# Groups of 768 nodes in place of 640 in the message stage and the finish of a graph network

### What is the reference?

```
h  = relu(layernorm(x));  x1 = x + mean over edges of h[src], by dst
h  = relu(layernorm(x1))
node    = mlp(h, W_node);  edge = mlp(edge_attr, W_edge)
message = mlp(concat(h[src], h[dst], edge), W_msg)
out = x1 + segment_sum(message, dst) + node
mlp(a, W) = gamma * (r - mean(r)) / sqrt(var(r) + eps) + beta,  r = relu(a @ W + b), statistics over all rows
```

### What does the change do?

A group becomes 768 nodes and edges: eight bins of 96 nodes, six tiles of 128 edges. There are then 66 groups in place of 79. Each bin still loads 128 rows. To make room in SBUF, y has one buffer in place of two, and the squares lie in memory shared with earlier stages. SyncE issues the load of y behind the bin loads of the group after next, and only after the last y was added; VectorE adds q before it finishes the gathered rows and scales y. Five edge products stay in `ps_f`; the sixth goes to unused columns of the first bank of `ps_q`, and VectorE adds them in two instructions. The finish has two PSUM banks per group and three such pairs in place of six banks.

```diff
-GE = 5 * P
+GE = 6 * P
-BIN = 80
-BINS = N // BIN
+BIN = 96
+BINS = -(-N // BIN)
...
-        y = sb("y", [P, 2, WP2, C])
-        sq, acc = sb("sq", [P, HALF, C]), sb("acc", [P, HALF, C])
+        y = sb("y", [P, WP2, C])
+        sq, acc = v.squares, sb("acc", [P, HALF, C])
...
-                def load_q_y(i, u):
+                def load_q(i, u):
...
-                    sp_wait(y_done, g - 1)
+
+                def load_y(i, u):
+                    g = number(i, u)
+                    sp_wait(y_done, g)
...
                         if exists(*at(i, u, 1)):
-                            load_q_y(*at(i, u, 1))
+                            load_q(*at(i, u, 1))
                         if exists(*at(i, u, LEAD2 - 1)):
                             edge_loads(*at(i, u, LEAD2))
                         if exists(*at(i, u, 2)):
                             load_rows(*at(i, u, 2))
+                        if exists(*at(i, u, 1)):
+                            load_y(*at(i, u, 1))
...
-                    rows = got[:, u % R, :, 0:C]
-                    dve.tensor_tensor(rows, rows, ps_f[:, 0:WP2 * C].rearrange("p (k c) -> p k c", k=WP2), ALU.add).then_inc(rows_ready, 1)
+                    rows, rest = got[:, u % R, 0:FIRST, 0:C], got[:, u % R, FIRST:WP2, 0:C]
+                    dve.tensor_tensor(rows, rows, ps_f[:, 0:FIRST * C].rearrange("p (k c) -> p k c", k=FIRST), ALU.add)
+                    dve.tensor_tensor(rest, rest, ps_q[:, EXTRA:EXTRA + (WP2 - FIRST) * C].rearrange("p (k c) -> p k c", c=C), ALU.add
+                                      ).then_inc(rows_ready, 1)
...
+                        add_q(i, u, 0)
                         if exists(*at(i, u, LEAD2 - 1)):
                             finish_rows(*at(i, u, LEAD2 - 1))
-                        scale_y(i, u)
-                        add_q(i, u, 0)
                         if not is_first(i, u):
                             accumulate(*at(i, u, -1), 1)
+                        scale_y(i, u)
                         add_y(i, u)
...
-                        m = pe.matmul(ps_f[:, k * C:k * C + WIDE], ef[:, k * P:(k + 1) * P], v.w_ef[:, :], start=True, stop=True)
+                        if k < FIRST:
+                            m = pe.matmul(ps_f[:, k * C:k * C + WIDE], ef[:, k * P:(k + 1) * P], v.w_ef[:, :], start=True, stop=True)
+                        else:
+                            c = EXTRA + (k - FIRST) * C
+                            m = pe.matmul(ps_q[:, c:c + C], ef[:, k * P:(k + 1) * P], v.w_ef[:, 0:C], start=True, stop=True)
...
-        ps_o = st.enter_context(nc.psum_tensor("ps_ofin", [P, BANKS * 512], F32))
+        ps_o = st.enter_context(nc.psum_tensor("ps_ofin", [P, BANKS * 2 * 512], F32))
```

More of the change, by code:

```diff
@@ L111, in program @@
         rows4 = keep("rows4", [P, 4 * C])
-        shared = keep("shared", [P, NODE_GROUPS * 3 * W])
-        kept = shared[:, :].rearrange("p (g k) -> p g k", k=3 * W)
+        shared = keep("shared", [P, 2 * EDGE_GROUPS * T + HALF * C])
+        kept = shared[:, 0:NODE_GROUPS * 3 * W].rearrange("p (g k) -> p g k", k=3 * W)
         tiles = EDGE_GROUPS * T
         src3, dst_f = shared[:, 0:tiles].bitcast(I32), shared[:, tiles:2 * tiles]
+        squares = shared[:, 2 * tiles:2 * tiles + HALF * C].rearrange("p (w c) -> p w c", c=C)
         grams = keep("grams", [C, 2, A1])
@@ L128, in program @@
         v.ea_n = ea_t
-        v.s_sum = s_sum
+        v.s_sum, v.squares = s_sum, squares
         v.bin_starts, v.src3, v.dst_f = bin_starts, src3, dst_f
@@ L586, in _ @@
                 assert n[0] == 13
[L588 to L591, removed]
+                link(dve.tensor_scalar(t1, dg, 5, None, shr))
+                link(dve.tensor_scalar(t1, t1, 683, None, ALU.mult))
+                dve.tensor_scalar(hi, t1, 16, None, shr)
+                link(dve.tensor_scalar(lo, t1, 11, LO - 1, shr, band))
                 dve.tensor_copy(hif, hi)
@@ L1630, in message_phase @@
     STEPS = GROUPS // U
-    assert GROUPS == STEPS * U + 1
+    assert GROUPS == STEPS * U
     NB1 = BIN + 1
@@ L1637, in message_phase @@
     NODES = A1
-    HW = BW * NB1 + A1 - NB1
+    HW = BW * NB1
+    FIRST = 5
+    EXTRA = HALF * C + WIDE - C
+    assert NODES == NB1 and FIRST * C + WIDE - C <= 512 and EXTRA + (WP2 - FIRST) * C <= 512
     with ExitStack() as st:
@@ L1665, in message_phase @@
         gathered, rows_stored = ([sem(f"{n}{r}") for r in range(R)] for n in ("gathered", "rows_stored"))
-        q_in, y_in = ([sem(f"{n}{u}") for u in range(2)] for n in ("q_in", "y_in"))
+        q_in = [sem(f"q_in{u}") for u in range(2)]
+        y_in = sem("y_in")
         s_stored = sem("s_stored")
@@ L1693, in pipe @@
                 body(i)
-            for i in range(STEPS - 2, STEPS + 1):
+            for i in range(STEPS - 2, STEPS):
                 body(i)
-        def groups(i):
-            return range(1 if is_last(i, STEPS + 1) else U)
         def is_first(i, u):
@@ L1704, in is_end @@
         def is_end(i, u):
-            return is_last(i, STEPS + 1)
+            return is_last(i, STEPS) and u == U - 1
         with nc.Block() as block:
@@ L1725, in load_q_y @@
                                  ).then_inc(q_in[u % 2], 16)
-                    sp_wait(y_done, g - 1)
+                def load_y(i, u):
+                    g = number(i, u)
+                    sp_wait(y_done, g)
                     k = NWIN - WP2 * (GROUPS - 1) if is_end(i, u) else WP2
-                    sp.dma_start(y[:, u % 2, 0:k, :], v.pqy_tab[bass.ds(g * GE, k * P), 2 * C:3 * C].rearrange("(w p) c -> p w c", p=P)
-                                 ).then_inc(y_in[u % 2], 16)
+                    sp.dma_start(y[:, 0:k, :], v.pqy_tab[bass.ds(g * GE, k * P), 2 * C:3 * C].rearrange("(w p) c -> p w c", p=P)
+                                 ).then_inc(y_in, 16)
                 def load_rows(i, u):
@@ L1738, in load_rows @@
                     if not exists(*need):
-                        need = (STEPS, 0)
+                        need = (STEPS - 1, U - 1)
                     for a in (at(*need, -d) for d in range(R)):
@@ L1757, in _ @@
                     if u == LEAD2 - 2:
-                        load_q_y(0, 0)
+                        load_q(0, 0)
+                        load_y(0, 0)
                         load_rows(0, 0)
@@ L1762, in step @@
                 def step(i):
-                    for u in groups(i):
+                    for u in range(U):
                         if exists(*at(i, u, 1)):
-                            load_q_y(*at(i, u, 1))
+                            load_q(*at(i, u, 1))
                         if exists(*at(i, u, LEAD2 - 1)):
@@ L1848, in scale_y @@
                     k = NWIN - WP2 * (GROUPS - 1) if is_end(i, u) else WP2
-                    wait(dve, y_in[u % 2], 16 * (times(i, u, 2) + 1))
-                    dve.tensor_tensor(y[:, u % 2, 0:k, :], y[:, u % 2, 0:k, :], v.rows4[:, 0:C].unsqueeze(1).to_broadcast([P, k, C]),
+                    wait(dve, y_in, 16 * (number(i, u) + 1))
+                    dve.tensor_tensor(y[:, 0:k, :], y[:, 0:k, :], v.rows4[:, 0:C].unsqueeze(1).to_broadcast([P, k, C]),
                                       ALU.mult).then_inc(y_scaled, 1)
@@ L1857, in add_y @@
                     wait(dve, y_scaled, g + 1)
-                    dve.tensor_tensor(x1, x1, y[:, u % 2, 0:k, :].rearrange("p w c -> p (w c)"), ALU.add).then_inc(y_done, 1)
+                    dve.tensor_tensor(x1, x1, y[:, 0:k, :].rearrange("p w c -> p (w c)"), ALU.add).then_inc(y_done, 1)
                 for u in range(LEAD2 - 1):
@@ L1882, in _ @@
                 pipe(dve, step)
-                accumulate(STEPS, 0, 1)
+                accumulate(STEPS - 1, U - 1, 1)
                 dve.wait_ge(acc_done, 2 * GROUPS)
@@ L1964, in _ @@
                 pipe(pe, step)
-                aggregate(STEPS, 0, 1)
+                aggregate(STEPS - 1, U - 1, 1)
                 pe.wait_ge(tail, 1)
@@ L2047, in _ @@
                 pipe(act, step)
-                take_sums(STEPS, 0, 1)
-                store_sums(STEPS, 0)
-                square(STEPS, 0, 1)
+                take_sums(STEPS - 1, U - 1, 1)
+                store_sums(STEPS - 1, U - 1)
+                square(STEPS - 1, U - 1, 1)
                 act.wait_ge(s_stored, 16 * GROUPS)
@@ L2059, in finish_phase @@
     STEPS = GROUPS // U
-    BANKS = 6
+    BANKS = 3
+    PER = WP2 // 2
+    assert GROUPS == STEPS * U and PER * C + P - C <= 512
     FW = P
@@ L2081, in pipe, with is_end, windows, bank @@
             body(0)
-            with engine.Fori(1, STEPS) as i:
+            with engine.Fori(1, STEPS - 1) as i:
                 body(i)
[L2084 to L2090, removed]
+            body(STEPS - 1)
+        def is_end(i, u):
+            return is_last(i, STEPS) and u == U - 1
+        def windows(i, u):
+            return K_END if is_end(i, u) else WP2
+        def bank(u, w):
+            return (u % BANKS) * 1024 + w // PER * 512 + w % PER * C
```

(23 more changed lines are left out.)

### What does the profiler show before the change?

The page is one execution under the profiler, slowest core; times in us unless marked ns, Lnnn a source line. Parts: engine busy times, 40 slices in busy tenths (PEclk is TensorE's granted clock), DMA queues, the critical chain, the costliest instruction groups (busy, mean ns, idle before and its releaser), DMA issues. The chain is left out here.

```text
span 1853.5 us, 41718 instructions
## 1 busy us (share of the span) xinstructions
PE 1446.5 (78%) x8932; PEld 1083.6 (58%) x8932; DVE 1161.7 (63%) x4078; ACT 930.5 (50%) x2267; POOL 843.2 (45%) x849
## 2 busy tenths in 40 slices
PE   6888525058888888888888599889999999997893
PEld 2222113047667666677676377677777777776892
DVE  6777675447766676767775256666666666666451
ACT  6999900025555555555554245555656656555000
POOL 1001100456666666666661376566666666660000
PEclk9999995569999999999998689999999999999897
DMA  4555590157878887788886298889889989986999
GB/s 130 189 174 177 174 47 9 49 146 228 240 228 233 232 240 223 231 234 233 235 236 161 62 198 211 196 212 211 206 214 212 214 208 207 213 202 155 287 356 262
DMA packets 544771, 364.95 MB, mean 197 GB/s; under 512 B 404767, under 2 KB 505891, under 8 KB 544712
## 3 DMA queue, kind: packets, MB, share of 16 engines
q1 hardware_dynamic: 402678, 243.48, 50.3%
q0 software_dynamic: 28592, 58.30, 13.2%
q10 hardware_dynamic: 113442, 62.54, 12.6%
HBM read 203.90 MB, written 160.21 MB: 196 GB/s over the span
## 5 line engine op out<-in xcount | busy, mean ns | idle before, releaser
L1421 POOL DMA_INDIRECT gotmp<-h_tab,idxmp x400 | 412.8, 1032 | 332.6 <-DMA edge_rows<-gotmp 119.0
L1779 POOL DMA_INDIRECT gotmq<-pqy_tab,shared x395 | 404.9, 1025 | 274.8 <-DMA edge_rows<-gotmq 121.0
L1552 PE MATMUL ps_omp<-w_cat,htmp 97*128 97x288 f32 x784 | 223.6, 430 | 70.3 <-ACT htmp L1605 70.3
L1533 PE MATMUL ps_aggmp<-ermp,hotmp 96*128 96x97 f32 x1568 | 193.5, 278 | 67.2 <-DVE hotmp L1460 67.2
L1533 PEld LDWEIGHTS ps_aggmp<-ermp,hotmp 96*128 96x128 f32 x1568 | 195.9, 196 | 78.1 <-issue 67.4
L1552 PEld LDWEIGHTS ps_omp<-w_cat,htmp 97*128 97x128 f32 x784 | 144.9, 195 | 128.4 <-ACT htmp L1605 51.9
L1929 PE MATMUL ps_qmq<-qmq,hot_tmq 128*128 128x128 f32 x1264 | 183.7, 289 | 42.0 <-ACT hot_tmq L1991 39.1
L1929 PEld LDWEIGHTS ps_qmq<-qmq,hot_tmq 128*128 128x128 f32 x1264 | 153.6, 192 | 103.6 <-ACT hot_tmq L1991 90.7
L376 PE MATMUL ps_e<-x,w_e 4*96 4x500 f32 x200 | 177.6, 1057 | 39.2 <-DMA x<-in_ea_t 38.2
L1611 ACT ACTIVATE mommp<-mommp,eps 128x4 f32<-128x4 f32 x98 | 29.1, 297 | 332.5 <-DVE mommp L1494 328.1
L1845 DVE TENSOR_TENSOR accmq<-accmq,sqmq 128x384 f32<-128x384 f32 x158 | 88.0, 557 | 123.2 <-ACT sqmq L2003 120.5
(11 more groups left out here) (192 smaller groups left out, 2407.2 us busy)
## 6 DMA issues: line engine op xcount, KB each, us to landing
pqy_tab<-pqymp SPq DMA_DIRECT2D x98, 576.0 KB, 3.3
ermq<-edge_rows SPq DMA_DIRECT2D x632, 49.0 KB
ermp<-edge_rows SPq DMA_DIRECT2D x392, 73.5 KB
st_tab<-s_tmq ACTq DMA_DIRECT2D x79, 280.0 KB
s_tfin<-st_tab SPq DMA_DIRECT2D x79, 280.0 KB, 5.5
edge_rows<-gotmp SPq DMA_DIRECT2D x100, 196.0 KB
edge_rows<-gotmq ACTq DMA_DIRECT2D x79, 245.0 KB
qmq<-pqy_tab SPq DMA_DIRECT2D x79, 240.0 KB
```

What stands on the lines that cost most here:

```text
L1421: pool.indirect_dma_start(got[:, u, k, 0:C], None, v.h1_tab[:, :], bass.IndirectOffsetOnAxis(ap=idx[:, u, 0, k:k + 1], axis=0)).then_inc(g ...
L1533: m = pe.matmul(ps_agg[:, u * 512 + w * A1:u * 512 + (w + 1) * A1], hot[:, u, w * SLOTS + r, :], er[:, u, w, r * ROW:r * ROW + A1], start= ...
L1552: m = pe.matmul(ps_o[:, w * 512:w * 512 + 3 * C], ht[:, u, w * P:(w + 1) * P], v.w_cat[:, :], start=True, stop=True)
L1779: pool.indirect_dma_start(got[:, j % R, k, 0:C], None, p_rows[:, :], bass.IndirectOffsetOnAxis(ap=v.src3[:, c:c + 1], axis=0)).then_inc(ga ...
```

### What were the times without the change?

| What | Value |
|---|---|
| Median of three runs | 1857.43 us (1851.14 to 1868.14) |
| The profiled execution's own time | 1855.04 us |
| Its span in the trace | 1853.5 us |
| TensorE (PE) busy | 1446.5 us, 78% |
| VectorE (DVE) busy | 1161.7 us, 63% |
| ScalarE (ACT) busy | 930.5 us, 50% |
| GpSimd (POOL) busy | 843.2 us, 45% |
| DMA packets, bytes | 544771, 364.95 MB |

### Faster or slower?

Change in run time: +2.4%.

The kernel became slower: 1902.62 us, median of four runs (1894.92 to 1908.51), against 1855.01 us for the kernel before in the runs beside it. The ratio is 1.024, with a 95% interval of 1.018 to 1.031. The forecast was 1806 us.

The account below looks back on a forecast made before the run. SyncE's queue was taken to bound the kernel before, then TensorE (8.6 us a group) and DMA (9.1) to lead; at 8.8 us, 66 groups take 581 us, 51 less than 632, the finish unchanged: 1806 us, range 1775 to 1842.

Parts of the forecast that it names:

- the pace of a group: Message stage: 8.8 us a group was taken for the change, 66 groups making 581 us, 51 us less than 632.
- SyncE's issues: Message stage: eight bin loads cost 8.0 us a group; 13 fewer groups alone would give 104 us.
- the single y: Message stage: VectorE waits for y's late load, 10.1 us a group, 1890 us; chance 0.08 for slower by any way.
- Fewer and larger groups: Message stage: 66 groups in place of 79, so SyncE's fixed cost falls away in 13; 581 us against 632.
- The sum for TensorE: Message stage: one more edge product and more edge features make 7.9 us a group, 8.6 at 92% busy.
- The DMA term: Message stage: packets a group rise from 3,391 to 3,864, making 8.2 us of DMA, 9.1 at 90% busy.
- SyncE's queue: Message stage before: the queue sets the pace, 7.76 us from one burst of eight issues to the next.

### Why was the prediction wrong?

**The main cause.** The kernel took 1902.6 us because of one store. In each group ScalarE copies the turned one-hots in two halves, and TensorE needs each copy to go on. The store of the finished rows stands ahead of the second copy in ScalarE's program, and it had to wait for rows that VectorE now finishes later, behind its first add of q. With nothing but that store moved behind the copy, the changed kernel took 1790.6 us, 112 us less, and was 3.4% faster than the kernel before (ratio 0.966, interval 0.961 to 0.970). With VectorE's order of the change alone, in groups of 640, the kernel before became slower by 7.9%, 2006 us.

**How it adds up.** Between 1200 and 1600 us, in the message stage, a group took 400 / 39 = 10.26 us in the changed kernel and 400 / 48 = 8.33 us with the store moved. The copy waited 1.43 us per group for the finished rows. TensorE, which needs the copy, sat idle 1.66 us a group in place of 0.34, and its busy time was 8.60 us a group in place of 8.00, for the same matmuls: the granted clock was 0.91 in the one and 1.00 in the other. So of 1.92 us a group 1.32 are waiting and 0.60 slower matmuls. In the group shown, TensorE stood idle from 1409.61 to 1411.23 us; the granted clock was 1.00 from 1406.0 to 1411.0 and 0.52 from there to 1413.5, near the lower of TensorE's two levels, 1.2 and 2.4 GHz; eight matmuls took 2.07 us there where 1.16 is usual. That the idle time drew the clock down was not tried by itself, but the clock came back with the wait gone, with the same work.

**Why the order was changed at all.** The sixth edge product lies in the first bank of q, and VectorE reads it there when it finishes the rows. In the kernel before, VectorE finished the rows from 1403.45 to 1404.09 us of its trace, while TensorE wrote q into that bank from 1403.65 to 1404.80. With the sixth product there, the old order would have had both at the bank at once. Behind the first add of q the read falls after this writing. The Trainium skill, "PSUM — Partial Sum Buffer", section "PSUM bank collisions raise a hardware error", has it that two engines must not touch the same bank and partitions at once, even at different columns; no run here shows such a collision. With the sixth product in free columns of the bank of the edge features, and the rows finished first again, the kernel took 1797.8 us.

**Why one late store held up the copy.** ScalarE runs its program in order: in the changed kernel's timeline the copy started at 1410.58, behind the store at 1410.00, though ScalarE had ended its last work at 1409.16. The Trainium skill, "PSUM — Partial Sum Buffer", section "Engine vs sequencer instructions", says that ScalarE's queue is strict FIFO; the trace agrees, with 1.41 us of idle time before the copy.

**The step that failed.** The prediction took the pace of a group from the engines' loads alone: 8.0 us for SyncE's issues, TensorE 8.6, the DMA engines 9.1, hence 8.8. A group of the changed kernel took 10.26 us in the middle of the stage, and 10.04 over the whole of it. The prediction had no term for the order of the work within a group, and this order put a wait of 1.43 us into each. VectorE's new order stood in the diff, and the trace of before had what prices it: the store at 1405.26 and the copy at 1405.81, and the add of q that ended at 1405.40, with 0.8 us of finishing (0.16 for a small copy and 0.64) now behind it. That puts the store at about 1406.4 and the copy more than 1 us later, on a chain that goes through TensorE and back twice in each group.

**The rival named.** The strongest way to a slower time was given as the single y, with 10.1 us a group, for which there was no sum, and 1890 us. That the time came near is luck, for the cause was another: in the changed kernel VectorE waited for the landing of y only 2.8 us in the whole stage. With the single y alone in groups of 640, the kernel took 1882.6 us (ratio 1.017, interval 1.006 to 1.028), with a wait for y of 28.7 us in 400. But its message loop was only 8.9 us longer in the profiled executions, and 15.0 us lay in stages ahead of it. So y has a small price at the old size, and no part that the trace shows in this loss.

**What was right.** Fewer and larger groups do pay. With the wait gone, 66 groups at 8.38 us take 553 us and 79 groups at 7.97 took 630. The sum for TensorE was near: 7.9 us of work forecast, 8.00 measured, and 8.33 with its gaps where 8.6 was forecast. The DMA term, 9.1 us, was too large: it kept the engines at the 90% share of before, and with the wait gone they went to 1.04 between 1200 and 1600 us. Their work itself was put at 8.2 us a group and came to 8.33 x 1.04 = 8.7.

**What stays open.** The prediction took SyncE's queue for the pace of the kernel before, from the 7.76 us between two bursts of eight issues. In that stretch its issues took 3.97 + 0.34 + 0.43 + 0.39 = 5.1 us and it stood waiting for the rest, so the queue may have followed the pace and not set it. No run tried this.

**What lies outside the stage.** Of the 39.5 us between the two profiled spans, 31.7 lie between the first and the last copy. The message stage began at 1049.7 us in place of 1042.0; over the six kernels traced it began between 1042.0 and 1061.8, and it was 1042.1 and 1050.6 in two whose earlier stages are those of the changed kernel. So this part is within the scatter of earlier stages. The finish added nothing.

### What carries over to other kernels?

A DMA issue that waits for another engine is an instruction in the program of the engine that issues it. On ScalarE here, whatever stood behind it waited as well, 1.43 us a group. When a change moves work on one engine, list who waits for that work and what stands behind each waiter, and put such an issue behind what the critical chain needs next. A pace worked out from the engines' loads knows nothing of this order: it said 8.8 us a group, and the same work took 10.26 us with the store ahead of the copy and 8.33 with the store behind it. Before trusting such a pace, walk one group through the timeline with the new order.

### What did the runs show that was not expected?

- A wait of ScalarE of 1.2 to 1.4 us in each group of some 10 us went with a lower granted clock of TensorE: 0.91 and 0.86 in the two kernels with the wait, 0.99 to 1.00 in the four without it, in the window from 1400 to 1600 us.
- The DMA share can pass 1 in the message stage, 1.04 and 1.05 at 228 to 230 GB/s, with 94% of the packets under 512 B (1200 to 1600 us); the 0.90 of the kernel before was no ceiling.
- Stages that the experiments left alone ended up to 20 us apart from one profiled execution to another, which is as much as the single y seemed to cost.
